# Reading small integers as fp16 subnormals in the relation sums, and laying keys ahead of an eviction in the count stage

## The chip, the core and the metric

The kernel runs on one core of one Trainium2 chip. The metric is device time in microseconds (us) of one execution; 5429.28 us is the median of three runs before the change (5424.74 to 5430.27). Engine names: PE is TensorE's matmul, PEld its weight load, DVE is VectorE, ACT is ScalarE, POOL is GpSimd, SP is SyncE, which issues DMAs.

## The reference

Four graph layers run one after the other over 3125 nodes and 103125 edges, each added to its input and followed by a layer norm. Only the last layer and the table that feeds it matter here:

```python
def _rgcn_layer(x, W, W_root, b, src, dst, edge_type, num_nodes, num_rel):
    h = jnp.einsum('nd,rdf->rnf', x, W)
    msg = h[edge_type, src]
    comb = dst * num_rel + edge_type
    cnt = jax.ops.segment_sum(jnp.ones(src.shape, dtype=x.dtype), comb, num_segments=num_nodes * num_rel)
    norm = 1.0 / jnp.clip(cnt[comb], 1.0)
    agg = jax.ops.segment_sum(msg * norm[:, None], dst, num_segments=num_nodes)
    return agg + x @ W_root + b
...
for l in range(weight.shape[0]):          # two layers, 8 relations, 64 features
    x = _rgcn_layer(x, weight[l], root[l], bias[l], src, dst, edge_type, num_nodes, num_rel)
```

So each node takes, for each of 8 relations, the mean of its neighbours' features under that relation.

## The kernel before

The kernel turns the graph into dense tables once and then works with matmuls. Nodes are cut into W = 25 windows of P = 128.

**Count stage** (`count_edges`, lines 351 to 532). It goes over 200 blocks of 16 target nodes. The edges are sorted by target, so a block's edges lie in a few tiles of 128 edges: always 4 fixed tiles, and more in an inner loop where a block needs them (227 such tiles in all). For each tile DVE writes a one-hot key `hot_k` (line 421, from `here`, the block's target numbers, and `now`, the tile's keys) and a one-hot `hot_l` (line 422). PE multiplies the two halves of the key by `hot_l`, two matmuls of 400 columns a tile (line 459): one half counts edges, the other adds 4 to the power of the edge's type, so that relation r's count ends in bits 2r and 2r+1 of a 16-bit word. ACT evicts a block's two sums into a panel (`keep`, line 501: it waits until PE has finished the block, then two copies, line 508), and SP stores a panel of 8 blocks by two DMAs of 800 KB. ACT also lays the keys of later blocks (`lay_two`, line 491): it loads a row of bounds into registers and writes `now` and `here` (lines 497 and 498) for two blocks at once. DVE waits with `laid` before the first tile of a block (line 435).

What sets the order: every engine takes its own queue in program order. ACT's is written out by hand in lines 515 to 523: for block u of 8 first `keep(w, u)`, then, where u is even, `lay_two(w, u + 2)`. So the keys of blocks n and n+1 (n even) stand in ACT's queue behind the eviction of block n-2, and that waits for PE. Four sets of `here`, `now` and of PSUM go round; `hot_k` and `hot_l` have two sets, so that DVE waits with `used` (line 425) for PE's work on the block before last.

**Relation stage** (`relation_sums`, lines 1751 to 1860, once for each of the two layers). For each of 25 windows SP loads the packed table (800 KB). DVE cuts out each relation's two bits (`cut_out`, line 1802: shift right by 2r, and with 3), which gives integers 0 to 3. These are made bf16 numbers in place: relations 1, 4 and 6 by DVE (`number`, line 1807), the other five by ACT (line 1843). PE then takes them as the stationary operand of 25 matmuls for each relation, with 194 moving columns of `hp` in the first layer and 192 in the second (line 1856). `hp` holds the node features split in three bf16 parts, and columns of ones, which give the counts in the first layer. When PE has finished a window, DVE's `finish` takes the sums out (lines 1809 to 1823: in the first layer three small operations for the reciprocal of the count, then a product, a sum over relations and an addition to `z`).

What sets the order: in DVE's queue `finish` of window w-1 stands behind the cut of relation 3 of window w, and the cut of relation 4 behind `finish`; a relation's `number` stands behind the next relation's cut. PE waits for each relation's numbers (`made`, line 1781), and DVE's cut of a relation waits until PE has used the one of the window before. `relation_rest` then adds what the two bits can't hold.

Of the kernel before, what the change touches and what calls it, by code (L numbers as in the profile page):

```python
# [9 lines left out]
F16 = mybir.dt.float16  # L10
BF16 = mybir.dt.bfloat16
U16 = mybir.dt.uint16
ACT = mybir.ActivationFunctionType
# [6 lines left out]
D = 64  # L20
NREL = 8
# [16 lines left out]
MINR = 6  # L38
NARROW = 16.0
PACKED = 3.0  # L40
EPS = 1e-5
NEG = -1e30

# [26 lines left out]
def wait_alone(eng, sem, value, passed):  # L70


    eng.wait_ge(sem, value)
    eng.sem_inc(passed, 1)
# [276 lines left out]
def count_edges(nc, k):  # L351
# [5 lines left out]
    with ExitStack() as ctx:  # L357
        sb = lambda n, s, d: ctx.enter_context(nc.sbuf_tensor(f"cnt_{n}", s, d))
        sem = lambda n: k.sem(f"cnt_{n}")
        SETS = 4  # L360
        FIX = k.cnt_fixed
        WC = k.cnt_windows
# [123 lines left out]
        @block.scalar  # L486
        def _(act):
            act.sem_inc(copied, SETS)
            act.wait_ge(ready, 1)

            def lay_two(w, u):
                row = k.cnt_row[:, w + u:w + u + 2, :] if isinstance(w, int) else k.cnt_row[:, ds(w + u, 2), :]
                bounds = ((0, T), (0, T + FIX + 1), (0, NT + WC * (T + FIX + 1)), (0, 1)) * 2
                found = load_row(act, row.rearrange("a w c -> a (w c)"), bounds)
                for j in range(2):
                    set_ = (u + j) % SETS
                    act.activation(now[set_][:, :, :], keys[:, ds(found[4 * j], FIX), :], ACT.Copy)
                    act.activation(here[set_][:, :], iota_k[:, :], ACT.Identity,  # L498
                                   bias=kbase[:, ds(w + (u + j), 1)]).then_inc(laid, 1)

            def keep(w, u):
                act.wait_ge(used, w * STEPS + (u + 3) * STEPS)
                m = act.snap(w // PER) if not isinstance(w, int) else w // PER
                if u == 0:
                    act.wait_ge(stored, m * 32 + 32)
                at = act.snap(m % 2) if not isinstance(w, int) else m % 2
                for c in range(2):
                    last = act.activation(  # L508
                        panel[c][:, ds(at, 1), :, u * CN:(u + 1) * CN].rearrange("p a b n -> p (a b) n"),
                        ps[u % SETS][:, c * CUT:c * CUT + LO].rearrange("p (b n) -> p b n", n=CN), ACT.Copy)  # L510
                last.then_inc(copied, 1)

            act.sem_inc(stored, 64)
            lay_two(0, 0)
            with act.Fori(0, WC - 2 * PER + 1, PER) as w:
                for u in range(PER):
                    keep(w, u)
                    if u % 2 == 0:
                        lay_two(w, u + 2)
            for u in range(PER):  # L520
                keep(WC - PER, u)
                if u % 2 == 0 and u + 2 < PER:
                    lay_two(WC - PER, u + 2)

        @block.sync
        def _(sp):
# [1224 lines left out]
def relation_sums(nc, k, first, name):  # L1751

    with ExitStack() as ctx:
        sb = lambda n, s, d: ctx.enter_context(nc.sbuf_tensor(f"{name}_{n}", s, d))
        sem = lambda n: k.sem(f"{name}_{n}")
        BY_V = (1, 4, 6)
        BY_A = tuple(r for r in range(NREL) if r not in BY_V)  # L1760
        packed = [sb(f"packed{u}", [P, W, P], U16) for u in range(2)]
        bits = [sb(f"bits{r}", [P, W, P], U16) for r in range(NREL)]
        count = [b[:, :, :].bitcast(BF16) for b in bits]
        over = sb("inv", [P, NREL], F32)
        COLS = HC if first else 3 * D
        prod = sb("prod", [P, NREL, 3 * D], F32)
        red = sb("red", [P, D], F32)
        ps = [ctx.enter_context(nc.psum_tensor(f"{name}_ps{u}", [P, 4 * CUT], F32)) for u in range(2)]
        packed_in = [sem(f"packed_in{u}") for u in range(2)]
        cut, made_a, made_v, used, freed, own_v = map(  # L1770
            sem, ("cut", "made_a", "made_v", "used", "freed", "own"))
        passed = [sem(f"passed{e}") for e in range(3)]
        block = ctx.enter_context(nc.Block())

        def windows(eng, body):
            body(0, 0)
            with eng.Fori(1, W - 1, 2) as w:
                body(w, 1)
                body(w + 1, 0)

        def made(eng, w, r, e):

            by, sem_ = (BY_V, made_v) if r in BY_V else (BY_A, made_a)
            wait_alone(eng, sem_, w * len(by) + (by.index(r) + 1), passed[e])

        @block.sync
        def _(sp):
            sp.sem_inc(cut, 2 * NREL)

            def load(w, u):  # L1790
                sp.wait_ge(cut, w * NREL + NREL)
                sp.dma_start(packed[u][:, :, :], k.packed[ds(w, 1), :, :, :].rearrange("w p b n -> p (w b) n")
                             ).then_inc(packed_in[u], 16)
            windows(sp, load)

        @block.vector
        def _(v):
            own = Own(v, own_v)

            def cut_out(w, u, r):  # L1800
                wait_alone(v, used, w * NREL + (r + 1), passed[0])
                v.tensor_scalar(bits[r][:, :, :], packed[u][:, :, :], 2 * r, 3,  # L1802
                                ALU.logical_shift_right, ALU.bitwise_and).then_inc(cut, 1)

            def number(w, r):
                wait_alone(v, cut, w * NREL + (r + 1 + 2 * NREL), passed[0])
                v.tensor_copy(count[r], bits[r][:, :, :]).then_inc(made_v, 1)  # L1807

            def finish(w, u, begun):
                own.at(begun)  # L1810
                wait_alone(v, used, w * NREL + 2 * NREL, passed[0])
                sums = ps[u][:, :].rearrange("p (r c) -> p r c", r=NREL)
                inv = k.inv[:, ds(w, 1), :].rearrange("p a r -> p (a r)")
                if first:
                    own.do(v.tensor_scalar(over[:, :], sums[:, :, 3 * D], 1.0, None, ALU.max))
                    own.do(v.reciprocal(over[:, :], over[:, :]))
                    own.do(v.tensor_scalar(inv, over[:, :], k.whole[:, 0:1], None, ALU.mult))
                own.do(v.tensor_tensor(prod[:, :, :], sums[:, :, 0:3 * D],
                                       inv.unsqueeze(2).broadcast_to([P, NREL, 3 * D]), ALU.mult))
                v.sem_inc(freed, 1)  # L1820
                own.do(v.tensor_reduce(red[:, :], prod[:, :, :].rearrange("p r (a d) -> p d (r a)", a=3), AX.X, ALU.add))
                z = k.z[:, ds(w, 1), :].rearrange("p a d -> p (a d)")
                own.did(v.tensor_tensor(z, z, red[:, :], ALU.add))
            FINISH = 6 if first else 3

            def window(w, u):
                wait_alone(v, packed_in[u], (w - u) * 8 + 16, passed[0])
                for r in range(NREL):
                    cut_out(w, u, r)
                    if r - 1 in BY_V:  # L1830
                        number(w, r - 1)
                    if r == 3 and not (isinstance(w, int) and w == 0):
                        finish(w - 1, 1 - u, (w - 1) * FINISH)
            windows(v, window)
            finish(W - 1, (W - 1) % 2, (W - 1) * FINISH)
            own.wait()

        @block.scalar
        def _(act):
            def window(w, u):  # L1840
                for r in BY_A:
                    act.wait_ge(cut, w * NREL + (r + 1 + 2 * NREL))
                    act.activation(count[r], bits[r][:, :, :], ACT.Copy).then_inc(made_a, 1)  # L1843
            windows(act, window)

        @block.tensor
        def _(pe):
            pe.sem_inc(used, NREL)
            pe.sem_inc(freed, 2)

            def window(w, u):
                wait_alone(pe, freed, w + 1, passed[2])
                for r in range(NREL):
                    made(pe, w, r, 2)
                    for b in range(W):
                        last = pe.matmul(ps[u][:, r * 2 * P:r * 2 * P + COLS], count[r][:, b, :],  # L1856
                                         k.hp[:, b, r, 0:COLS], start=(b == 0), stop=(b == W - 1),
                                         skip_group_check=True)
                    last.then_inc(used, 1)
            windows(pe, window)  # L1860
# [199 lines left out]
```

## Time and profile before

| What | Value |
|---|---|
| median of three runs | 5429.28 us (5424.74 to 5430.27) |
| the profiled execution | 5429.03 us, of which the span is 5427.4 us |
| PE busy | 3836.7 us, 71% of the span |
| DVE busy | 3721.2 us, 69% |
| ACT busy | 2076.8 us, 38% |
| POOL busy | 1418.3 us, 26% |
| mean granted TensorE clock | 0.771 of full speed |
| count stage | about 60 to 668 us from the span's start |
| relation sums, first layer | first cut at 4427.74 us, last matmul at 4870 us |
| relation sums, second layer | first cut at 4964.54 us, last matmul at 5387 us |

The span runs from the first to the last instruction; the profiled execution's own time is 1.6 us longer. The busy shares are averages over stages with different limits, so a stage is read by itself: which engine is busy all the time in it, and what the others wait for.

### The profile page before, as it was taken

What the parts mean: (1) busy time and instruction counts of PE and PEld (TensorE: products, weight loads), DVE (VectorE), ACT (ScalarE), POOL (GpSimd) and SP (SyncE); (2) the same over time, 40 slices, a digit from 0 to 9 for tenths busy, and PEclk for the clock granted to TensorE, in tenths of its full rate; (3) what the DMA queues carried; (4) which work ended last, traced back from release to release, by engine and by line L of the source; (5) the groups of instructions that cost most, each with busy time, mean ns of one, the idle gap of its engine ahead of it and who ended that gap; (6) DMA issues with size and microseconds to landing.
All of it is one profiled execution on the core that took longest, in us unless ns stands there. A gap on an engine that the chain in (4) does not pass through costs nothing. (4 is left out here: it accounts for less than half of the span.)

```text
span 5427.4 us, 105778 instructions
## 1 busy us (share of the span) xinstructions
PE 3836.7 (71%) x31278; PEld 2926.8 (54%) x31283; DVE 3721.2 (69%) x8862; ACT 2076.8 (38%) x2842; POOL 1418.3 (26%) x1703
## 2 busy tenths in 40 slices
PE   4777776725454544454455699998999879988997
PEld 2333376714444444444444455554555559986997
DVE  7888767755566555665662477774777678886887
ACT  2444433011111111111111256563556658765885
POOL 0000000017777777777777000000000000000000
PEclk8999888955555555555555699997999969996998
DMA  1111144722222222222212122111122121102111
GB/s 41 71 72 60 72 179 155 271 46 61 60 60 60 61 60 58 56 65 55 60 48 48 44 73 69 64 55 56 63 70 72 43 74 48 48 30 81 48 48 31
DMA packets 235329, 371.54 MB, mean 68 GB/s; under 512 B 169839, under 2 KB 175973, under 8 KB 235142
## 3 DMA queue, kind: packets, MB, share of 16 engines
q1 hardware_dynamic: 190006, 264.11, 15.0%
q0 software_dynamic: 41536, 85.08, 5.9%
q10 hardware_dynamic: 3600, 20.48, 0.9%
q14 instruction: 147, 1.20, 0.1%
q8 instruction: 40, 0.66, 0.1%
HBM read 292.58 MB, written 76.99 MB: 68 GB/s over the span
## 5 line engine op out<-in xcount | busy, mean ns | idle before, releaser
L1073 POOL DMA_INDIRECT en_got<-edge_q,en_now x1296 | 1302.6, 1005 | 409.4 <-issue 320.7
L1262 PE MATMUL en_t<-ident,en_got 128*128 128x128 f32 x1296 | 361.2, 434 | 963.6 <-DVE en_got L1156 963.6
L1300 ACT ACTIVATE en_hid<-en_t 128x512 f32<-128x512 f32 x324 | 193.4, 597 | 1655.3 <-DMA en_got<-edge_q,en_now 1187.2
L1262 PEld LDWEIGHTS en_t<-ident,en_got 128*128 128x128 f32 x1296 | 231.6, 217 | 1042.0 <-DVE en_got L1156 1042.0
L1270 PEld LDWEIGHTS en_o<-en_w2s,en_hid 128*128 128x128 f32 x2592 | 582.7, 333 | 0.0
L1270 PE MATMUL en_o<-en_w2s,en_hid 128*128 128x64 f32 x2592 | 577.4, 411 | 0.0
L1156 DVE TENSOR_TENSOR en_got<-en_got,p (+1 forms) x324 | 224.6, 693 | 439.8 <-ACTq L1294 398.8
L459 PE MATMUL cnt_ps<-cnt_hot_l,cnt_hot_k 128*128 128x400 bf16 x1600 | 353.1, 355 | 157.3 <-DVE cnt_hot_l L422 82.2
L1856 PE MATMUL r0s_ps<-hp,r0s_bits 128*128 128x194 bf16 x5000 | 422.5, 247 | 29.1 <-DVE r0s_bits L1807 16.0
L1856 PEld LDWEIGHTS r0s_ps<-hp,r0s_bits 128*128 128x128 bf16 x5000 | 417.2, 98 | 34.3 <-issue 34.0
L1856 PE MATMUL r1s_ps<-hp,r1s_bits 128*128 128x192 bf16 x5000 | 418.1, 245 | 13.8 <-ACT r1s_bits L1843 13.1
L1856 PEld LDWEIGHTS r1s_ps<-hp,r1s_bits 128*128 128x128 bf16 x5000 | 413.0, 97 | 18.8 <-issue 18.6
L1843 ACT ACTIVATE r0s_bits<-r0s_bits 128x3200 bf16<-128x3200 uint16 x125 | 347.8, 2857 | 99.1 <-DVE r0s_bits L1802 99.1
L1843 ACT ACTIVATE r1s_bits<-r1s_bits 128x3200 bf16<-128x3200 uint16 x125 | 347.8, 2857 | 79.4 <-DVE r1s_bits L1802 79.4
L421 DVE TENSOR_SCALAR cnt_hot_k<-cnt_here,cnt_now 128x128 f32<-128x128 int16 x800 | 272.4, 341 | 91.1 <-ACT cnt_here L498 71.9
L459 PEld LDWEIGHTS cnt_ps<-cnt_hot_l,cnt_hot_k 128*128 128x128 bf16 x1600 | 140.4, 103 | 342.0 <-DVE cnt_hot_l L422 174.9
L508 ACT ACTIVATE cnt_panel<-cnt_ps 128x400 f32 (+2 forms) x400 | 179.4, 500 | 293.3 <-PE cnt_ps L459 292.7
L1051 POOL IOTA en_place<- 128x3200 int16 x1 | 2.8, 2804 | 1092.8 <-issue 1092.8
L1479 ACT ACTIVATE a0s_ext<-a0s_t 128x512 f32<-128x512 f32 (+1 forms) x325 | 184.7, 576 | 201.5 <-PE a0s_t L1531 201.5
L1479 ACT ACTIVATE a1s_ext<-a1s_t 128x512 f32<-128x512 f32 (+1 forms) x325 | 184.7, 576 | 201.1 <-PE a1s_t L1531 201.1
L1609 DVE CUSTOM_DVE_ANT_0 a0s_seen<-a0s_seen,a0s_rows 128x768 f32<-128x768 f32 x200 | 192.0, 998 | 101.0 <-ACT a0s_seen L1472 101.0
L1609 DVE CUSTOM_DVE_ANT_0 a1s_seen<-a1s_seen,a1s_rows 128x768 f32<-128x768 f32 x200 | 192.0, 998 | 99.9 <-ACT a1s_seen L1472 99.9
(384 smaller groups left out, 7118.6 us busy)
## 6 DMA issues: line engine op xcount, KB each, us to landing
en_got<-edge_q,en_now POOLq DMA_INDIRECT x1296, 2.5
count_panels<-cnt_panel SPq DMA_DIRECT2D x25, 800.0 KB, 3.4
type_panels<-cnt_panel SPq DMA_DIRECT2D x25, 800.0 KB, 4.8
c0s_panel<-count_panels SPq DMA_DIRECT2D x25, 800.0 KB, 4.4
count_rows<-c0s_rows ACTq DMA_DIRECT2D x25, 800.0 KB, 3.5
c1s_panel<-count_panels SPq DMA_DIRECT2D x25, 800.0 KB, 5.3
c1s_rows<-count_rows SPq DMA_DIRECT2D x25, 800.0 KB, 7.0
en_raw<-count_panels SPq DMA_DIRECT2D x25, 800.0 KB
```

Of the source, the lines that this page charges most:

```text
L421: v.tensor_scalar(keyed, here[u][:, :], key_at, power_at, ALU.is_equal, ALU.mult)
L459: last = pe.matmul(ps[u][:, c * CUT:c * CUT + LO], halves[:, c, :], lows, start=fresh, stop=True, skip_group_check=True)
L508: last = act.activation(panel[c][:, ds(at, 1), :, u * CN:(u + 1) * CN].rearrange("p a b n -> p (a b) n"), ps[u % SETS][:, c * CUT:c * CUT ...
L1073: pool.indirect_dma_start(out=got[:, i, j, :], out_offset=None, in_=k.q[:, :], in_offset=bass.IndirectOffsetOnAxis(ap=now[i][:, j:j + 1], ...
L1156: v.tensor_tensor(rows, rows, k.p[:, ds(w, 1), :].broadcast_to([P, F, H]), ALU.add).then_inc(added, 1)
L1262: last = pe.transpose(tps[i % 2][:, j * P:(j + 1) * P], got[:, i, j, :], k.ident[:, :])
L1270: last = pe.matmul(ops[i % 2][:, j * D:(j + 1) * D], hid[i % 2][:, j * P:(j + 1) * P], w2s[:, :], start=True, stop=True, skip_group_check= ...
L1300: act.activation(hid[i % 2][:, :], tps[i % 2][:, :], ACT.Relu).then_inc(lined, 1)
L1479: act.activation(ext[(u + j) % 2][:, 0:2 * n * P], tps[slot(j)][:, 0:2 * n * P], ACT.Copy).then_inc(lined, 1)
L1609: last = v.tensor_tensor_reduce(seen[u][:, h, a:b], seen[u][:, h, a:b], rows[u][:, a:b], 1.0, 0.0, ALU.mult, ALU.add, den[u][:, h, c:c + 1])
L1843: act.activation(count[r], bits[r][:, :, :], ACT.Copy).then_inc(made_a, 1)
L1856: last = pe.matmul(ps[u][:, r * 2 * P:r * 2 * P + COLS], count[r][:, b, :], k.hp[:, b, r, 0:COLS], start=(b == 0), stop=(b == W - 1), skip ...
```

## The change

Two separate edits. In the count stage ACT's order changes: for an even block `lay_two` comes before `keep` of the same block.

```diff
             with act.Fori(0, WC - 2 * PER + 1, PER) as w:
                 for u in range(PER):
-                    keep(w, u)
                     if u % 2 == 0:
                         lay_two(w, u + 2)
+                    keep(w, u)
             for u in range(PER):
-                keep(WC - PER, u)
                 if u % 2 == 0 and u + 2 < PER:
                     lay_two(WC - PER, u + 2)
+                keep(WC - PER, u)
```

In the relation stage the conversion goes: the 16-bit words with the integers 0 to 3 are handed to PE as fp16, in which they are subnormals (the integer times 2 to the power of -24), as stationary operand beside the bf16 `hp`. PE waits for the cut itself. In the first layer the counts are brought back with a factor of 2 to the power of 24 (`WHOLE`) in two operations that were there before, and the stored reciprocal carries that factor into both layers.

```diff
+WHOLE = 2.0 ** 24
...
-        BY_V = (1, 4, 6)
-        BY_A = tuple(r for r in range(NREL) if r not in BY_V)
...
-        count = [b[:, :, :].bitcast(BF16) for b in bits]
+        count = [b[:, :, :].bitcast(F16) for b in bits]
...
-            def number(w, r):
-                wait_alone(v, cut, w * NREL + (r + 1 + 2 * NREL), passed[0])
-                v.tensor_copy(count[r], bits[r][:, :, :]).then_inc(made_v, 1)
...
-                    own.do(v.tensor_scalar(over[:, :], sums[:, :, 3 * D], 1.0, None, ALU.max))
+                    own.do(v.tensor_scalar(over[:, :], sums[:, :, 3 * D], WHOLE, 1.0, ALU.mult, ALU.max))
                     own.do(v.reciprocal(over[:, :], over[:, :]))
-                    own.do(v.tensor_scalar(inv, over[:, :], k.whole[:, 0:1], None, ALU.mult))
+                    own.do(v.tensor_scalar(inv, over[:, :], k.whole[:, 0:1], WHOLE, ALU.mult, ALU.mult))
...
                 for r in range(NREL):
                     cut_out(w, u, r)
-                    if r - 1 in BY_V:
-                        number(w, r - 1)
...
-        @block.scalar
-        def _(act):
-            def window(w, u):
-                for r in BY_A:
-                    act.wait_ge(cut, w * NREL + (r + 1 + 2 * NREL))
-                    act.activation(count[r], bits[r][:, :, :], ACT.Copy).then_inc(made_a, 1)
-            windows(act, window)
...
                 for r in range(NREL):
-                    made(pe, w, r, 2)
+                    wait_alone(pe, cut, w * NREL + (r + 1 + 2 * NREL), passed[2])
```

## Rows read from the trace of the kernel before

**Rows 1.** Waits in the count stage: who waits for whom, us in total, times, longest.

```profile
PE cnt_ps L459 <- DVE cnt_hot_l L422: 82.2, 64, 17.2
PE cnt_ps L459 <- issue: 75.4, 67, 2.2
DVE cnt_hot_k L421 <- ACT cnt_here L498: 71.9, 89, 3.2
DVE cnt_hot_k L421 <- PE cnt_ps L459: 17.8, 21, 1.2
PE cnt_ps L459 <- ACT cnt_panel L508: 0.9, 1, 0.9
```

**Rows 2.** Windows: busy time of each engine over the whole count stage.

```profile
core 0: us, PE busy (x) PEld busy (x) DVE busy (x) ACT busy (x) POOL busy (x), PEclk, DMA share, GB/s
60.00:668.00 608.00, 448.23 (x2054) 186.33 (x2054) 514.92 (x2054) 268.51 (x801) 0.00 (x0) 0.94 0.16 65
```

**Rows 3.** Timeline of one pair of blocks: start us, us, engine, [idle before].

```profile
466.97 1.83 PE L459 MATMUL cnt_ps<-cnt_hot_l,cnt_hot_k 128*128 128x400 bf16 x8
...
467.95 0.90 ACT L508 ACTIVATE cnt_panel<-cnt_ps 128x400 f32 x2 [1.17 <-PE cnt_ps L459]
...
469.02 0.21 ACT L497 ACTIVATE cnt_now<-cnt_keys 128x12 f32 x1 [0.18 <-issue]
...
469.14 0.39 ACT L498 ACTIVATE cnt_here<-cnt_iota_k,cnt_kbase 128x128 int16<-128x128 f32 x1
...
469.68 0.34 DVE L421 TENSOR_SCALAR cnt_hot_k<-cnt_here,cnt_now 128x128 f32<-128x128 int16 x1 [0.32 <-ACT cnt_here L498]
```

**Rows 4.** Timeline: the stage's first wait, and one beside a panel's store.

```profile
60.81 0.35 DVE L421 TENSOR_SCALAR cnt_hot_k<-cnt_here,cnt_now 128x128 f32<-128x128 int16 x1 [3.23 <-ACT cnt_here L498]
...
282.16 0.21 ACT L497 ACTIVATE cnt_now<-cnt_keys 128x12 f32 x1 [1.41 <-issue]
...
282.80 0.35 DVE L421 TENSOR_SCALAR cnt_hot_k<-cnt_here,cnt_now 128x128 f32<-128x128 int16 x1 [2.65 <-ACT cnt_here L498]
```

**Rows 5.** Waits in the relation sums of the first layer.

```profile
DVE r0s_inv L1815 <- PE r0s_ps L1856: 49.7, 25, 7.3
PEld r0s_ps L1856 <- issue: 34.0, 25, 13.2
PE r0s_ps L1856 <- DVE r0s_bits L1807: 16.0, 24, 0.7
PE r0s_ps L1856 <- ACT r0s_bits L1843: 13.1, 1, 13.1
```

**Rows 6.** Waits in the relation sums of the second layer.

```profile
PEld r1s_ps L1856 <- issue: 18.6, 25, 13.2
```

**Rows 7.** Timeline of one window, first layer.

```profile
4538.01 0.17 DVE L1815 TENSOR_SCALAR r0s_inv<-r0s_ps 128x8 f32<-128x8 f32 x1 [1.58 <-PE r0s_ps L1856]
...
4543.92 1.90 DVE L1802 TENSOR_SCALAR r0s_bits<-r0s_packed 128x3200 uint16<-128x3200 uint16 x2
4545.73 0.99 DVE L1807 CAST r0s_bits<-r0s_bits 128x3200 bf16<-128x3200 uint16 x1
...
4546.86 16.83 PE L1856 MATMUL r0s_ps<-hp,r0s_bits 128*128 128x194 bf16 x200 [0.68 <-DVE r0s_bits L1807]
...
4564.35 1.83 PE L1856 MATMUL r0s_ps<-hp,r0s_bits 128*128 128x194 bf16 x20 [0.66 <-DVE r0s_bits L1807]
```

**Rows 8.** Timeline of the first layer's start.

```profile
4427.74 2.80 DVE L1802 TENSOR_SCALAR r0s_bits<-r0s_packed 128x3200 uint16<-128x3200 uint16 x3 [4.91 <-DMA r0s_packed<-type_panels]
4428.77 16.67 ACT L1843 ACTIVATE r0s_bits<-r0s_bits 128x3200 bf16<-128x3200 uint16 x6 [9.27 <-DVE r0s_bits L1802]
...
4431.78 13.42 PE L1856 MATMUL r0s_ps<-hp,r0s_bits 128*128 128x194 bf16 x138 [13.09 <-ACT r0s_bits L1843]
```

**Rows 9.** Windows, second layer: a full stretch, then (its matmul tile alone) one window.

```profile
5000.00:5100.00 100.00, 99.83 (x1200) 98.64 (x1199) 88.74 (x85) 83.28 (x31) 0.00 (x0) 1.00 0.15 49
...
5062.00:5076.00 14.00, 14.00 (x173) 14.00 (x171) 1.76 (x1) 1.00 0.18 59
```

**Rows 10.** Groups: weight loads of two types, and the first layer's matmul.

```profile
L1856 PEld LDWEIGHTS r0s_ps<-hp,r0s_bits 128*128 128x128 bf16 x5000 | 417.2, 98 | 34.3 <-issue 34.0
L1262 PEld LDWEIGHTS en_t<-ident,en_got 128*128 128x128 f32 x1296 | 231.6, 217 | 1042.0 <-DVE en_got L1156 1042.0
L1856 PE MATMUL r0s_ps<-hp,r0s_bits 128*128 128x194 bf16 x5000 | 422.5, 247 | 29.1 <-DVE r0s_bits L1807 16.0 <-ACT r0s_bits L1843 13.1
```

More of the change, by code:

```diff
@@ L1769, in relation_sums @@
         packed_in = [sem(f"packed_in{u}") for u in range(2)]
-        cut, made_a, made_v, used, freed, own_v = map(
-            sem, ("cut", "made_a", "made_v", "used", "freed", "own"))
+        cut, used, freed, own_v = map(sem, ("cut", "used", "freed", "own"))
         passed = [sem(f"passed{e}") for e in range(3)]
@@ L1779, in windows @@
                 body(w + 1, 0)
-        def made(eng, w, r, e):
-            by, sem_ = (BY_V, made_v) if r in BY_V else (BY_A, made_a)
-            wait_alone(eng, sem_, w * len(by) + (by.index(r) + 1), passed[e])
         @block.sync
```

## The prediction

> **What bounds the kernel now.** The change touches two stages, so I read each by itself: first who waits for whom there, then busy time over the stage, then a timeline of one round to see which wait closes the loop.
>
> In the count stage the waits show DVE idle for 71.9 us on ACT's keys (89 times), 17.8 us on PE (21 times), and PE idle for 82.2 us on DVE's one-hots, but only 0.9 us on an eviction [rows 1]. Over the stage DVE is busy 514.92 of 608 us, PE 448.23, ACT 268.51 [rows 2]. So DVE is the engine nearest to being full, and most of its idle time is ACT's doing, although ACT works less than half the time. The timeline says why [rows 3]: PE's matmuls from 466.97 end a block, at 467.95 ACT starts that block's eviction, behind it come the keys (469.02) and the target numbers (469.14, landed 0.39 later), and 0.15 us after that DVE starts, having stood still for 0.32. This is a loop over two blocks: DVE, PE, eviction, keys, DVE. Near a panel's store it is worse: ACT itself stands 1.41 us ahead of the keys, and DVE waits 2.65 [rows 4].
>
> In the relation sums PE is the bound. In the first layer it waits 24 times for DVE's conversion (16.0 us) and once, at the start, for ACT's (13.1) [rows 5]. In between it is dense: 200 matmuls in 16.83 us, the last of which lasts 0.247, hence (16.83 - 0.247)/199 = 83.3 ns each [rows 7, 10]. The second layer has hardly a gap: 1200 records in 100 us [rows 9].
>
> **The change: the count stage.** The keys of blocks n and n+1 now follow the eviction of block n-3, not n-2. That is one block earlier: 514.92/200 = 2.57 us at DVE's pace, 608/200 = 3.04 us at the present one [rows 2]. A wait of DVE for keys goes whole if it is shorter than that. The mean one is 71.9/89 = 0.81 us [rows 1], and even 2.65 is about that size [rows 4]. The first wait (3.23 us, before any block [rows 4]) stays. So 71.9 - 3.2 = 68.7 us is what can go.
>
> What is late next? DVE's own work and its waits on PE: 514.92 + 17.8 + 3.2 = 536 us. PE's bill is 448.23 busy and 75.4 in which its own queue held it up (issue) [rows 1, 2]: 524 us, below DVE's but not by much; two sets of one-hots let DVE run ahead by up to two blocks. I let 5 us come back under other names, six waits of the size of DVE's present ones on PE (17.8/21 = 0.85 us [rows 1]), and take 64. Bounds: 86 at best, if the 17.8 us on PE go too because DVE has instructions queued by then; 34 at worst of this kind, if half comes back. A loss has a place as well: the eviction of an even block now stands behind the keys. From 467.95 to 469.53 one set takes 1.6 us, the other 0.4 more [rows 3], so it is up to 2 us late, near a store (282.16 - 1.41 - 0.90 = 279.85 to 282.65, and 0.4 [rows 4]) 3.2. Four PSUM sets cover that: PE needs the evicted set three blocks later, 3 x 2.57 = 7.7 us, and waited for one only once [rows 1]. Without that cover it would cost up to 100 x 2 = 200 us. The panel's store waits for the last block of eight, an odd one, which gets no keys ahead of it; ACT has time to catch up by then (268.51 of 608 us). No instruction or DMA is added or taken away here.
>
> **The change: the relation stage.** Taken out: 75 casts on DVE and 125 on ACT in each layer. ACT's hid behind PE but for the first, so only the places where PE waited count.
>
> (1) Gap at relation 4, first layer. From 4546.86 to 4564.35 a window takes 17.49 us; 200 x 83.3 ns is 16.66, so the gap is 0.83 us, of which the timeline shows 0.66 as idle and the rest under the last matmul's end [rows 7]. There are 24: 24 x 0.83 = 19.9 us. What is late next? DVE's finish starts at 4538.01 and the cut of relation 4 ends at 4543.92 + 0.99 = 4544.91; it was the next cut and the cast (from 4545.73, 0.99 long) that made PE late. Without a gap PE would want relation 4 at 4546.86 - 0.83 = 4546.03, so the cut is 1.1 us early. Later cuts come every 0.9 us against PE's 25 x 83.3 = 2.1 us. Covered.
>
> (2) The same gap in the second layer, whose finish lacks three small operations. PE's weight loads stood 18.6 us on issue, 13.2 of it at the start [rows 6]: 5.4 us over 24. The windows agree: 173 records in 14 us with three in flight at its start make 82.4 ns, 1197 in 100 us make 83.5, and 200 x 1.1 ns x 24 is 5.3 us [rows 9]. I take 5; the cut is earlier still than in the first layer.
>
> (3) Start of each layer. DVE's first cut starts at 4427.74, ACT at 4428.77, PE at 4431.78 [rows 8]. PE will start when ACT did, within 0.1: 2.95 us, twice: 5.9 us. The first matmuls are slower than the rest (138 records in 13.42 us [rows 8]) and will stay so.
>
> Costing nothing: the second operation in two DVE instructions of 8 columns, one of which takes 0.17 us now [rows 7]; and the ACT engine being free, since nobody else needs it there. Sum: 19.9 + 5 + 5.9 = 30.8 us, from 25 if the starts gain nothing to 31.
>
> (4) The type itself. No fp16 operand goes to PE anywhere in the trace. The nearest rows are bf16 weights of the same shape, 98 ns a load, hidden at a pace of 83.3, and f32 weights, 217 ns [rows 10]. Nothing can be gained below bf16: the pace follows the columns (194 at 83.3 ns, 192 at 82.4), so the load is hidden already. At the other end, if an fp16 load cost 217 ns and PE went at that pace, 10,000 x (217 - 83) = 1340 us would be lost. I take bf16's price, the row with the same number of bytes.
>
> The bf16 loads of 98 ns are already longer than the pace [rows 10]. The Trainium skill, TensorE: Matmul & The Clock Gate, LDWEIGHTS (loading the stationary operand), puts a load at columns over 1.2, which for 128 is 107 ns, an estimate by that page; its section on weight-path perf modes says that any type but FP32 with 128 weights is loaded faster. By the first rule, and unhidden, the sum would be 10,000 x 24 ns = 240 us worse, 5574; by the second, nothing. The row of 98 ns is under the first; no run here shows fp16.
>
> **Sum.** 64 + 30.8 = 94.8 us. From the profiled execution, 5429.03, that is 5334; the median, 5429.28, is 0.25 above it and changes nothing.
>
> **Rivals.**
> - PE takes DVE's place in the count stage: the bills of 536 and 524 us are near enough for each to hold up the other, and DVE's waits return as waits on PE. For it: PE's 75.4 us of issue, some of it beside stores. Against it: DVE can run ahead. Half of 68.7 lost: 34 + 31 = 65 us, 5364.
> - ACT was only the last of several: the same instants also see DVE's own register loads, and the stage keeps its time. Against it: DVE starts 0.15 us after the numbers land [rows 3]. Only the relation stage gains: 5398.
> - PE still waits at relation 4, now for the cut, because finish slips: only the starts are saved there: 5429 - 64 - 6 = 5359.
> - Slower: fp16 weights load more slowly, in the 10,000 matmuls of line 1856. It decides at 94.8 us/10,000 = 9.5 ns, that is from a pace of 92.8 ns on; at the f32 price the time is 5334 + 1340 = 6674. The page's rule of 107 ns belongs here.
>
> **How the numbers follow.** The forecast gets 0.62, PE's taking over 0.20, no gain in the count stage 0.05, relation 4 0.06, slow weights 0.07. The forecast's own range is 5318 (the 17.8 us nearly gone too) to 5350. To hold eight in ten I reach to 5372, past the second and the fourth case. Faster by over 0.2% (11 us, about what a measurement can tell from no change): all but slow weights, 0.93. Of that last case 0.02 lies near 92.8 ns and comes out within 0.2%, 0.05 slower.
>
> **What would show it.** Right: DVE's wait on ACT's target numbers near 3 us in all, DVE busy about the same 515 us in a stage some 64 us shorter; dense matmuls of 83.3 ns from relation to relation, the first starting right behind the first cut; relation sums of the first layer 23 us shorter, of the second 8. Wrong: new waits of DVE on PE or of PE on evictions in the count stage; a gap ahead of relation 4; fp16 loads above 98 ns or a pace above 83.3; ACT's keys still late beside the stores.

## The result and the profile after

The changed kernel takes 5335.99 us (median of four runs, 5332.37 to 5339.48) against 5428.47 for the kernel before in the same comparison: a ratio of 0.983 with a 95% interval of 0.9813 to 0.9847, which is 83 to 102 us. The forecast was 5334, from 5318 to 5372. The profiled execution took 5332.37 us, its span is 5330.5.

First the page of the changed kernel: busy time of the engines, then groups (busy, mean ns of one | idle before, releaser). Its lines are numbered a little differently: 460 was 459, 1835 was 1856, 1795 was 1802.

```profile
PE 3787.4 (71%) x31278; PEld 2926.4 (55%) x31283; DVE 3576.2 (67%) x8712; ACT 1378.4 (26%) x2592; POOL 1415.3 (27%) x1703
...
L1835 PE MATMUL r0s_ps<-hp,r0s_bits 128*128 128x194 bf16 x5000 | 418.5, 248 | 10.2 <-DVE r0s_bits L1795 10.2
L1835 PEld LDWEIGHTS r0s_ps<-hp,r0s_bits 128*128 128x128 f16 x5000 | 418.0, 98 | 10.6 <-issue 10.4
L1835 PE MATMUL r1s_ps<-hp,r1s_bits 128*128 128x192 bf16 x5000 | 415.2, 246 | 10.1 <-DVE r1s_bits L1795 10.1
L1835 PEld LDWEIGHTS r1s_ps<-hp,r1s_bits 128*128 128x128 f16 x5000 | 414.6, 97 | 10.7 <-issue 10.3
```

ACT loses a third of its work (2076.8 to 1378.4 us), which is worth nothing by itself. What counts is the idle time before PE's matmuls in the relation sums: in the first layer 29.1 us before [rows 10], now 10.2, and that is the stage's start alone. The weight loads read "f16" and last 98 ns, as they did in bf16.

The waits of the count stage in the changed kernel (us in total, times, longest), and its busy time:

```profile
PE cnt_ps L460 <- DVE cnt_hot_l L423: 90.9, 70, 17.0
PE cnt_ps L460 <- issue: 50.0, 39, 2.4
ACT cnt_now L498 <- issue: 23.8, 97, 0.5
DVE cnt_hot_k L422 <- PE cnt_ps L460: 12.2, 14, 1.8
DVE cnt_more_k L422 <- PE cnt_ps L460: 10.2, 9, 2.2
DVE cnt_hot_k L422 <- issue: 8.2, 15, 1.8
DVE cnt_hot_k L422 <- ACT cnt_here L499: 5.7, 9, 3.2
```

```profile
60.00:606.00 546.00, 409.63 (x2054) 185.92 (x2054) 507.48 (x2054) 265.88 (x801) 0.00 (x0) 0.97 0.18 73
```

DVE's wait on ACT has gone from 71.9 us to 5.7 [rows 1], of which 3.2 is the first wait, before any block. New is `more_k`: DVE waits for PE to free one of the two slots of the extra tiles, 10.2 us. All of DVE's waits together fell from 91.5 to 36.3 us. DVE's 2054 instructions are busy 507.48 us where they were 514.92 [rows 2]. PE's bill fell as well: 409.63 us busy and 50.0 of issue, where it was 448.23 and 75.4 [rows 1, 2], at a mean granted clock of 0.97 against 0.94.

PE and the cuts in the relation sums' first layer, timeline (start, us):

```profile
4360.18 4.60 DVE L1795 TENSOR_SCALAR r0s_bits<-r0s_packed 128x3200 uint16<-128x3200 uint16 x5 [4.93 <-DMA r0s_packed<-type_panels]
...
4361.32 2.91 PE L1835 MATMUL r0s_ps<-hp,r0s_bits 128*128 128x194 bf16 x17 [10.21 <-DVE r0s_bits L1795]
...
4454.82 37.42 PE L1835 MATMUL r0s_ps<-hp,r0s_bits 128*128 128x194 bf16 x447
```

PE starts 1.14 us after the first cut began, where it was 4.04 [rows 8], and 447 matmuls in one run, over two windows, means that no gap is left: (37.42 - 0.248)/446 = 83.3 ns each, the dense pace of before [rows 7].

By stage, from the first instruction to the last of the two traces:

| stretch | before | after | difference |
|---|---|---|---|
| count stage, DVE's first key to its last | 604.2 us | 541.2 us | -63.0 |
| relation sums, first layer, from the first cut to the next stage's first instruction | 448.8 | 425.9 | -22.9 |
| the same, second layer | 428.3 | 421.9 | -6.5 |
| everything else | 3946.1 | 3941.5 | -4.6 |

The last line I don't put down to the change: 3.7 of its 4.6 us lie in the stage of edge maxima, which no kernel here touches and which took between 1859.2 and 1865.9 us in the traces of this study. The three lines above it make 92.4 us, and the two medians differ by 92.5.

### The profile page after: what moved, and what is told of

It is laid out like the page before. It is cut to its first block and busy times, and to the rows that moved or that the text cites. A ratio compares the mean times of both kernels' runs of the same rounds, so it can differ in the third digit from the quotient of the medians.

```text
span 5330.5 us, 104794 instructions
## 1 busy us (share of the span) xinstructions
PE 3787.4 (71%) x31278; PEld 2926.4 (55%) x31283; DVE 3576.2 (67%) x8712; ACT 1378.4 (26%) x2592; POOL 1415.3 (27%) x1703
## 5 line engine op out<-in xcount | busy, mean ns | idle before, releaser
L460 PE MATMUL cnt_ps<-cnt_hot_l,cnt_hot_k 128*128 128x400 bf16 x1600 | 328.0, 342 | 138.1 <-DVE cnt_hot_l L423 90.9
L1835 PE MATMUL r0s_ps<-hp,r0s_bits 128*128 128x194 bf16 x5000 | 418.5, 248 | 10.2 <-DVE r0s_bits L1795 10.2
L1835 PEld LDWEIGHTS r0s_ps<-hp,r0s_bits 128*128 128x128 f16 x5000 | 418.0, 98 | 10.6 <-issue 10.4
L1835 PEld LDWEIGHTS r1s_ps<-hp,r1s_bits 128*128 128x128 f16 x5000 | 414.6, 97 | 10.7 <-issue 10.3
L423 DVE TENSOR_SCALAR cnt_hot_l<-cnt_iota_l,cnt_now 128x400 bf16<-128x400 f16 x800 | 253.7, 317 | 0.0
L1543 PE MATMUL a1s_o<-a1s_ext,va 128*64 128x128 f32 x2500 | 204.1, 286 | 39.8 <-ACT a1s_ext L1480 39.8
```

Source lines behind the costliest of these rows:

```text
L423: return v.tensor_scalar(lows, iota_l[:, :], low_at, None, ALU.is_equal)
L460: last = pe.matmul(ps[u][:, c * CUT:c * CUT + LO], halves[:, c, :], lows, start=fresh, stop=True, skip_group_check=True)
L1543: last = pe.matmul(ops[u][h * D:(h + 1) * D, 0:P], k.va[:, b + i, h * D:(h + 1) * D], ext[(u + j) % 2][:, (2 * i + h) * P:(2 * i + h + 1) ...
```

## The experiments

All differ from the kernel before or the changed one by what is shown. Stage times are between first and last instruction, as in the table.

**The two edits apart.** `e1_count` is the kernel before with the new order in the count stage, `e2_relation` the changed kernel with the old order.

> The kernel before with ACT's new order in the count stage alone. Theory: the two edits are independent and this one is worth what the count stage lost between the two traces, 63 us: 5428 - 63 = 5365 us, DVE's first to last instruction in the stage 541 us where it was 604, DVE's wait on ACT's target numbers about 6 us. Rival: part of the 4.5 us that the two spans differ by outside the three stages belongs to this edit: 5361 us, and the other stages shorter here too. Relation stages as before: gaps of 0.83 us ahead of relation 4 in the first layer.

> The changed kernel with ACT's old order in the count stage: the relation edit alone. Theory: 22.9 us in the first layer (19.9 from 24 gaps, 2.9 from the start) and 6.5 in the second, 29.4 in all: 5428 - 29 = 5399 us; count stage 604 us and 72 us of DVE's wait on ACT as before. Rival: the two edits help each other or other stages gain with this one: below 5395 or above 5403 us.

Measured: count alone 5373.31 us against 5432.52, ratio 0.9893 (0.9877 to 0.991), that is 49 to 67 us less; stage 544.1 us, DVE's wait on ACT 6.5 us. Relation alone 5404.92, ratio 0.9946 (0.993 to 0.9963), 20 to 38 us less; the layers are 21.7 and 6.3 us shorter and the count stage takes 604.8. In the count edit's run the 24 gaps ahead of relation 4 stand as they did. The waits of DVE in the count stage of `e2_relation`:

```profile
DVE cnt_hot_k L422 <- ACT cnt_here L499: 72.9, 90, 3.2
DVE cnt_hot_k L422 <- PE cnt_ps L460: 17.4, 20, 1.2
```

So each edit does its own part in its own stage, and they add up: 59 + 28 = 87 against 92.5, a difference smaller than the width of the intervals. Both times lie above what was expected (5373 for 5365, and 5405, just past the 5403 from which the second rival was to hold), but so does the kernel before in this comparison, 5432.52 for 5428; what was gained is 59 for 63 and 28 for 29 us. There is no sign of a hidden help between the edits; one of a few microseconds isn't excluded.

**The type alone.** The kernel before, with its conversions kept but writing fp16 numbers:

```diff
-        count = [b[:, :, :].bitcast(BF16) for b in bits]
+        count = [b[:, :, :].bitcast(F16) for b in bits]
```

> The kernel before, with the five conversions of ACT and the three of DVE kept, but writing fp16 numbers 0 to 3 in place of bf16 ones: the type alone, without subnormals and with no wait removed. Theory: fp16 as the stationary operand costs what bf16 does, and all of the gain is the conversion's waits: matmuls at 83.3 ns in the first layer, 82.4 in the second, weight loads of 97 to 98 ns, 24 gaps of 0.83 us ahead of relation 4, time within 4 us of 5428. Rival: fp16 by itself changes the pace or the load, and the conversion's waits were worth less or more than 29 us.

Measured: one run, 5436.8 us, 0.2 us above the slowest run of the kernel before in that comparison (5425.74 to 5436.61) and 4.3 above its median, so the total misses the expected 4 us. The stages answer better: 448.4 and 429.7 us where the kernel before has 448.8 and 428.3, 24 gaps in each layer, dense pace 83.3 and 82.5 ns. From its page:

```profile
L1856 PE MATMUL r0s_ps<-hp,r0s_bits 128*128 128x194 bf16 x5000 | 422.2, 247 | 29.3 <-DVE r0s_bits L1807 15.9
L1856 PEld LDWEIGHTS r0s_ps<-hp,r0s_bits 128*128 128x128 f16 x5000 | 417.0, 98 | 34.5 <-issue 34.3
```

Beside bf16's 417.2 us and 98 ns [rows 10]: fp16 weights cost the same, and in the changed kernel, where the integers are left as subnormals, the load and the pace are the same again. So the type by itself gains nothing, and the relation edit's gain is the conversion's waits.

The Trainium skill, TensorE: Matmul & The Clock Gate, says in its section on weight-path perf modes that 128 weights of any type but FP32 take the fast load. These rows agree in that fp16 loads as bf16 does, in 98 ns, and FP32 takes 217 [rows 10]; whether 98 ns is the load that is meant, no run here shows. The 107 ns that the Trainium skill's LDWEIGHTS section on that page gives for 128 columns, the forecast's rival, isn't what fp16 gets.

**How much room relation 4 has.** In the changed kernel's trace the cut of relation 4 ends 1.14 us (second layer 1.75) before PE starts on it. `e4_one_more` puts one more DVE operation of a cut's size ahead of it, `e5_two_more` two (its diff stands here; the other has range(1)):

```diff
                 for r in range(NREL):
+                    if r == 4:
+                        for j in range(2):
+                            v.tensor_scalar(spare[j][:, :, :], packed[u][:, :, :], 2 * r, 3,
+                                            ALU.logical_shift_right, ALU.bitwise_and)
                     cut_out(w, u, r)
```

> The changed kernel with one more DVE operation in each window, of the cut's size (into a tile that nobody reads), ahead of the cut of relation 4, so that this cut ends 0.90 us later. In the changed kernel's trace the cut ends 1.14 us before PE wants it in the first layer and 1.75 us in the second. Theory: that slack is real, so there is no gap and both relation sums stay as long as they are (first cut to last matmul 419.6 and 416.3 us), though DVE works 45 us more in the two layers. Rival: DVE's time ahead of relation 4 is still on the path: 24 x 0.9 = 22 us more in each layer.

> The same with two such operations: the cut of relation 4 ends 1.80 us later. Theory: in the first layer it is 1.80 - 1.14 = 0.66 us late, and with the 0.1 us from DVE's end to PE's start a gap of 0.7 to 0.8 us comes back ahead of relation 4, 24 times: 16 to 18 us more; in the second layer 1.80 - 1.75 = 0.05, with the 0.1 us 1 to 4 us more. Rival: 24 x 1.8 = 43 us more in each layer; or none, if PE never waited for DVE there.

Measured with one: 5334.46 us, first cut to last matmul 419.5 and 415.5 us, no gap; 45 us of DVE work for nothing. With two: 5356.89 us, first layer 17.2 us longer, with 24 gaps in which matmuls start 0.812 us apart, 0.73 more than 83 ns; second layer 3.8 us longer. The matmuls' groups of `e4_one_more` and then of `e5_two_more`, first layer:

```profile
L1840 PE MATMUL r0s_ps<-hp,r0s_bits 128*128 128x194 bf16 x5000 | 418.4, 247 | 10.2 <-DVE r0s_bits L1796 10.2
```

```profile
L1840 PE MATMUL r0s_ps<-hp,r0s_bits 128*128 128x194 bf16 x5000 | 422.0, 247 | 23.7 <-DVE r0s_bits L1796 23.7
```

The idle time of 10.2 us is the start in both; with two operations 13.5 us of gaps come on top (the rest of each gap lies under the last matmul's end). So the cover is real, and as wide as the trace says: in the first layer it takes 0.9 us and not 1.8.

**One lay of four.** The kernel before, with only the lay at u = 0 put ahead:

```diff
                 for u in range(PER):
+                    if u == 0:
+                        lay_two(w, u + 2)
                     keep(w, u)
-                    if u % 2 == 0:
+                    if u in (2, 4, 6):
                         lay_two(w, u + 2)
```

> The kernel before with one of the four lays of eight blocks put ahead of the eviction: the one at u = 0, right behind a panel's store, which lays the keys of blocks 8m+2 and 8m+3. The relation stage is as before. DVE's 69.6 us of waits ahead of the first tile of a block were 10.0 us before blocks 8m, 27.7 before 8m+2, 23.2 before 8m+4 and 8.7 before 8m+6. Theory: each wait is its own lay's, and goes with it: 25 us less (22 to 30), the count stage 579 us where it was 604. Rival 1: all lays are alike, a quarter of 63: 588 us. Rival 2: what is gained at one lay is lost at the next, since the loop over two blocks is closed again there: 596 us or more.

Measured: 5414.26 us, the stage 587.1 us, 17 less. The waits:

```profile
DVE cnt_hot_k L421 <- ACT cnt_here L498: 51.6, 66, 3.2
DVE cnt_hot_k L421 <- PE cnt_ps L459: 17.9, 20, 1.2
DVE cnt_more_k L421 <- PE cnt_ps L459: 5.6, 7, 1.1
```

A miss: 17 and not 25. The number is that of the first rival (all lays alike), but not for its reason. Sorted by block, DVE's wait ahead of blocks 8m+2 fell from 27.7 to 2.2 us in this trace: the lay's own wait goes nearly whole, as the theory said. But the wait ahead of 8m+4, at the next lay, grew from 23.2 to 28.5, and 5.6 us came back as waits of extra tiles on PE, while those ahead of 8m and 8m+6 stayed (13.3 and 8.5; the 13.3 holds the 3.2 of the first wait). So the second rival has a part: some of what one lay gains is lost at the next place.

The trace shows one thing more. ACT's register loads for the keys are long beside a panel's store: 24 of 100 last over 0.9 us in the kernel before, all at u = 0. Here it is 1 of 100, and in the changed kernel none: put ahead, the load at u = 0 ends some 0.1 us before the store begins. So at 8m+2 the earlier place and the shorter load came together, and this run doesn't part them.

**What is left in the count stage: the store?** DVE's remaining waits come in rounds, and the register loads of a block's bounds (`spans`, line 388), which no view counts as busy, stand in the trace with 0.6 us and beside a panel's store with up to 1.8: on PE 24 of 99 last over 0.9 us, on DVE 7. So I doubled the suspect: every panel is stored twice, the second time to a copy.

```diff
-                for out, of in zip((k.a, k.packed), panel):
+                for out, of in tuple(zip((k.a, k.packed), panel)) + tuple(zip(again, panel)):
```

> The changed kernel, in which SP stores each panel of the count stage twice (the second time to a copy that nobody reads): four DMAs of 800 KB in place of two. What is left of DVE's waits in the count stage (PE 22.4 us, issue 8.2) has two readings. Theory: PE's and DVE's queues stand still when they load a block's bounds beside a store (PE's issue, longest 2.4 us), so with the store twice as long more loads fall into it: PE's issue 50 us grows to 75 or more, DVE's waits by 15 to 30 us, the stage from 541 to 556 to 571 us. Rival: PE is simply nearly full, and stores have no part in it: 541 us within 3.

Measured: 5354.78 us, the stage 552.2 us, 8 to 11 more than with single stores (541.2 to 544.1 in four traces of that order). Between the two expectations, and not in the place that the theory named:

```profile
ACT cnt_now L499 <- issue: 50.9, 91, 1.5
PE cnt_ps L461 <- issue: 47.5, 31, 2.4
DVE cnt_hot_k L423 <- ACT cnt_here L500: 18.8, 13, 3.2
```

PE's issue did not grow (50.0 to 47.5), and its long loads are 24 as before. It is ACT that stands longer before the keys (23.8 to 50.9 us), since the longer store now reaches its load at u = 2 (23 loads over 0.9 us where there were none), and DVE's wait on ACT is back at 18.8. A store does lengthen loads, DVE's too: 22 of 99 are long now, not 7. But DVE's waits on PE and issue didn't grow with it (30.6 us before, 27.9 here). Whether the first store has a part in them, this run can't tell. The whole time is 19 us longer than the changed kernel's; the rest lies between the count stage and the relation sums, where the traces differ by up to 12 us without an edit (3758 to 3770 us; 3770 here).

**Loading the bounds earlier.** DVE and PE load the bounds for u = 2 and 3 one block earlier (DVE's lines are shown; PE's are changed alike):

```diff
-                    if u == 1:
-                        following = spans(v, w + 2)
+                    if u == 0:
+                        later = spans(v, w + 2)
+                    if u == 1:
+                        following = later
...
```

> The changed kernel, in which DVE and PE load the bounds of blocks u = 2 and 3 of four while they work on u = 0, not on u = 1: one block earlier, before a panel's store has begun. The same loads, the same number. Theory (loads beside a store hold up the queues): PE's issue falls from 50 us to below 30, DVE's waits on PE and issue from 31 us to 12 or less, the count stage from 541 to 520 to 527 us, the time from 5336 to about 5318. Rival: a load costs the same wherever it stands, or PE is nearly full: 541 us within 4, 5336. Against the theory also: PE's load may fall just on the store's begin, then half of that.

Measured: 5379.35 us, ratio 0.9902 (0.9887 to 0.9917): 43 us slower than the changed kernel, the opposite of what I expected. The stage takes 583.5 us. No load of DVE is long any more (none of 99 over 0.9 us), and yet:

```profile
DVE cnt_hot_k L422 <- PE cnt_ps L462: 27.5, 48, 1.1
...
PE cnt_ps L462 <- issue: 20.6, 24, 2.4
DVE cnt_more_k L422 <- PE cnt_ps L462: 18.4, 10, 2.7
DVE cnt_hot_k L422 <- issue: 16.7, 24, 1.0
DVE cnt_hot_k L422 <- ACT cnt_here L503: 9.9, 11, 3.2
```

The stage's busy times (PE, PEld, DVE, ACT, POOL), then the granted clock and the DMA:

```profile
60.00:646.00 586.00, 442.78 (x2054) 195.56 (x2054) 512.72 (x2054) 267.73 (x801) 0.00 (x0) 0.92 0.16 67
```

DVE's waits in these lines make 72.5 us where they were 36.3. One round shows the part on issue (timeline of this kernel):

```profile
306.41 0.33 DVE L422 TENSOR_SCALAR cnt_more_k<-cnt_here,cnt_keys 128x128 int16 x1
306.67 0.31 DVE L423 TENSOR_SCALAR cnt_more_l<-cnt_iota_l,cnt_keys 128x400 f16 x1
...
307.85 0.35 DVE L422 TENSOR_SCALAR cnt_hot_k<-cnt_here,cnt_now 128x128 f32<-128x128 int16 x1 [0.87 <-issue]
```

Register loads of DVE began at 304.15 and 306.69 us. At the first, the end of the loop, DVE had work queued. At the second, 2.5 us later, it had not, and stood still for 0.87. PE loads twice in the same block as well, and DVE's waits on PE are 45.9 us where they were 22.4. So the theory about the store falls, and I put another in its place: a load is free as long as the engine has enough work queued, and two loads within one block are not.

A rival stays beside it. TensorE's granted clock was lower in this stage, a mean of 0.92 against 0.97: it stood at the 1.2 GHz level for 95 us in all, against 30 in the changed kernel's trace. Of DVE's waits 23 us lie within half a microsecond of those stretches, against 10 of the 36.3. So the clock can have a part in the longer waits, but most of them stand elsewhere. Nor does the run part DVE's loads from PE's, as both were moved.

**Testing that: fewer loads, and loads evenly apart.** `e9_one_load` loads the bounds of four blocks at once at the loop's head; `e10_even` keeps the two loads and moves the second half a block later, on DVE as here and on PE alike:

```diff
-                    if u == 1:
-                        following = spans(v, w + 2)
                     for s in range(1, STEPS):
                         fixed(w, u, s)
+                    if u == 1:
+                        following = spans(v, w + 2)
...
```

> The changed kernel, in which DVE and PE load the bounds of four blocks at once at the head of their loop, in place of two blocks there and two more at u = 1: half as many loads, of twice the size, 2.5 blocks' time and more between them. Theory after the run with the bounds early: a load costs what it lasts beyond the work that the engine has queued, and two loads within 2.5 us are one too many; so fewer loads, far apart, cost less. DVE's waits on PE and issue fall from 31 us to some 15, the count stage from 541 to 544 us to 525 to 532, the time from 5336 to about 5322. Rival: the longer load (16 values and their register operations) outlasts the queued work each time, and the stage takes 545 us or more. Second rival: the run with the bounds early was slow for another reason, and this one stays at 541 to 544.

> The changed kernel with the second load of bounds on DVE and PE half a block later, behind the last tiles of block u = 1: the two loads of a round of four blocks are two blocks apart each way (before: 1.5 and 2.5). Theory (spacing): the waits of DVE that now stand at u = 1 and u = 3 shrink, the stage takes 535 to 541 us. Rival (nearness to the store): half a block later the load falls into the store more often on DVE (7 of 99 long loads in the changed kernel), and the stage takes 545 to 552 us.

Measured for `e9_one_load`: 5338.32 us, 0.9833 (0.9818 to 0.9847), the same as the changed kernel; the stage 538.6 us, DVE's waits 35.4. The expected gain isn't there. The loads of DVE and PE now last about 1.1 us each, and apart from the first wait most of DVE's waits (24 of 31.6 us) stand at the loop's heads, where the load is. That is what the first rival said, that the longer load outlasts the queued work, though the stage doesn't reach its 545 us. PE's issue fell to 9.9 us, but 37.3 us of waits on evictions took its place:

```profile
PE cnt_ps L458 <- ACT cnt_panel L505: 37.3, 21, 1.9
...
PE cnt_ps L458 <- issue: 9.9, 19, 0.6
```

Measured for `e10_even`: 5316.26 us, 0.979 (0.9774 to 0.9806), the stage 520.7 us. That is 14 us better than the best that was expected and 20 us faster than the changed kernel, whose interval it doesn't touch: the direction was foreseen, the size not. Its waits and busy time:

```profile
PE cnt_ps L460 <- issue: 23.5, 40, 1.0
PE cnt_ps L460 <- ACT cnt_panel L509: 11.6, 8, 1.7
DVE cnt_hot_k L422 <- PE cnt_ps L460: 7.2, 8, 1.1
DVE cnt_hot_k L422 <- issue: 4.1, 5, 1.1
DVE cnt_hot_k L422 <- ACT cnt_here L499: 3.2, 1, 3.2
DVE cnt_more_k L422 <- issue: 1.9, 8, 0.3
DVE cnt_more_k L422 <- PE cnt_ps L460: 1.6, 2, 1.0
```

```profile
60.00:586.00 526.00, 416.68 (x2054) 180.74 (x2054) 505.54 (x2054) 270.15 (x801) 0.00 (x0) 0.97 0.19 76
```

PE has as many long loads as in the changed kernel (24 of 99, 26.4 us over 0.6 us each against 26.5), still beside the store, and its issue has halved. DVE's waits are 18.0 us in all. Two kernels that only move the same loads lie 63 us apart (5379.35 and 5316.26), so their place decides, and not their length alone. That the work queued at that place is the reason is my reading; it fits the timeline above, and no run tests it alone. PE's waits on evictions, which the changed kernel doesn't have, are 11.6 us here. This is the fastest kernel of the study.

## Why the prediction was right

The time was 2 us off, and the mechanism in both stages is the one that was forecast. That the sum came out so near is in part luck: not each term has the size that was given, and two errors in the count stage cancel.

- **Count stage, 64 us forecast, 63.0 in the trace** (60.1 to 63.0 in the four traces of that order). The loop DVE, PE, eviction, keys is broken: 71.9 us of waiting fell to 5.7. That no eviction would be late on PE's path holds: PE's wait on evictions (0.9 us before) isn't among the changed kernel's waits any more.

  But the step "what is late next" had two errors that cancel. I let 5 us of waits come back and DVE's waits be about 28 us; they are 36.3, with a kind that I hadn't named (extra tiles on PE, 10.2) and issue (8.2). And I took DVE's busy time as fixed ("about the same 515 us"), which is wrong: it fell by 7.4 us. Several kernels show the pattern: 514.92 us of busy time with 113 waits in the kernel before, 512.80 with 95 (`e8_one_lay`), 512.72 with 94 (`e7_bounds_early`), 507.48 with 47, 505.54 with 24 (`e10_even`): 0.1 us for each wait. Instructions of DVE overlap a little in a stream (a key of 0.34 us starts 0.26 before the next instruction), and one that follows a wait doesn't; that reading fits, no run tests it alone. PE's bill was taken as fixed too, at 524 us. It fell to 460, at a higher granted clock (0.97 against 0.94); how much of the fall is the clock's, no run shows.

  A second thing that the forecast didn't have: ACT's long loads beside the store are gone in the new order, not only covered. What they would still cost there is open: with 23 long loads at the next lay DVE waits 13 us more on ACT (18.8 against 5.7, `e6_store_twice`), while in `e10_even` 19 are long, up to 1.4 us, and DVE doesn't wait for them. Most of the gain can't hang on it: of the 69.6 us of DVE's waits ahead of a block's first tile, 41.9 stood at the other three lays, whose loads were short already.
- **Gaps of the first layer, 19.9 forecast.** From first to last matmul 438.25 us became 418.21: 20.0. The 1.1 us by which the cut of relation 4 was to be early is 1.14, and the runs with one and two more operations show its edge.
- **Gaps of the second layer, 5 forecast: the mis-sized term.** The gaps made 24 x 0.19 = 4.5 us, and they are gone. But from first to last matmul only 3.6 were won (418.5 to 414.9), since the first matmuls, which run slower, took longer here: 50 matmuls in 6.4 us against 5.4 before. That varies from trace to trace (5.4 to 7.0 us over both layers) and I don't put it down to the change: in `e4_one_more`, with the same matmuls, it is 5.6. The forecast had them as slow as before.
- **Starts, 5.9 forecast.** PE starts 2.90 us nearer to the first cut in each layer: 5.8.
- **The type at bf16's price.** Shown by `e3_f16_numbers`, and by the changed kernel's own loads of 98 and 97 ns.

Of the rivals, PE did take over a part of DVE's waits, 22.4 us where it was 17.8; the price I gave for it, half of 68.7, was far too high. The rival that ACT's wait was only the last of several has a core as well: the register loads that it named are behind a good part of what remains. Moving them, in `e10_even`, took DVE's waits from 36.3 to 18.0 us and the stage from 541.2 to 520.7.

## What to carry to other kernels

Work that an in-order engine does for later rounds belongs ahead of its wait on the present one, as long as the buffers are free by then. In the trace such a case shows as a wait on an engine that is half idle. Small integers needn't be converted for PE, if their bits are already numbers of a 16-bit float and a power of two can be taken out at the end. What must then be checked is whether the engine that makes them (here DVE) still hands them over before PE wants them. And where an engine's queue stalls, here at a register load, look at what work is queued at that place: moved by half a block the load was worth 20 us, bunched with another one it cost 43, in this kernel.

## What the runs showed of the hardware

- A register load of 8 values lasts 0.6 us on PE and DVE (0.55 on ACT) and up to 1.8 beside two DMAs of 800 KB; one of 16 values lasts 1.1 us. In the waits it is seen only as issue. In the changed kernel ACT's loads moved ahead of the store by the way: issue before the keys fell from 45.1 us (longest 1.4) to 23.8 (longest 0.5).
- fp16 subnormals as weights beside bf16 moving data: 98 ns a load, 83.3 ns a matmul of 194 columns, as bf16.
- In this stage each wait in DVE's stream of short instructions goes with about 0.1 us of busy time more, beside the wait's own length (514.92 us with 113 waits, 505.54 with 24).
